# Setup reordered and five empty edge tiles not gathered in a two-layer graph network on one Trainium2 core

## The chip, the cores and the metric

The program runs on one core of one Trainium2 chip (trn2). TensorE (PE) multiplies matrices, VectorE (DVE) and ScalarE (ACT) work element by element, GpSimd (POOL) issues the gathers, SyncE (SP) issues nearly all other transfers, and 16 DMA engines carry out what these queues hold. The metric is device time in microseconds (us) of one execution, lower is better.

## The reference, cut to what matters

Two message-passing layers run over the same 200000 edges between 6250 nodes of 160 features (64 scalars, 32 vectors of 3). The destinations are sorted, and denser at small numbers. Each layer does this (layer 0 shown; layer 1 has five message parts instead of four, and a gate behind it):

```python
x1s, x1v = ...                       # node features through small weights, scaled by node attributes
weight = silu(edge_length_embedded @ W_fc1) @ W_fc2
gs, gv = x1s[edge_src], x1v[edge_src]            # one row of 160 numbers per edge
mid0a = w0 * gs * e_s
mid0b = w3 * (einsum('euc,ec->eu', gv, e_v) / SQRT3)
mid1a = w1[:, :, None] * gs[:, :, None] * e_v[:, None, :]
mid1b = w2[:, :, None] * gv * e_s[:, :, None]
agg = segment_sum(edge_feat, edge_dst, num_segments=n) / 4
...                                  # agg through small weights, plus a self term
x = layernorm(x + layer(x))
```

## The kernel before, in words

**Tiles.** An edge tile is 128 edges, a group (`GE`) four tiles, a body (`GPB`) four groups. 200000 edges are padded to 392 groups in 98 bodies, 200704 slots. The padding is 704 slots, five and a half tiles, and lies at the end: group 390 has one and a half padded tiles, and all of group 391 is padding. `lay_out` on the host gives the padded edges source row 0 and zero attributes, so their gathers fetch row 0 of the table 128 times each and their messages are zero. Nodes are 50 tiles of 128.

**Phases.** Five follow one another, each a block at whose end all engines meet: setup (`setup_phase`), edges of layer 0 (`edge_phase`), nodes of layer 0, edges of layer 1, nodes of layer 1. In setup all node tiles are multiplied with the first weights and stored to `table0`, which the gathers of layer 0 read. The gathers can therefore start only when setup is over.

**The edge phase.** POOL issues one indirect DMA for each tile (`gather`, L542), four for a group, into `rows[j]`, j being the group's place in its body. There are four such buffers, so from the second body on a group's gathers wait until the sums of the group four earlier are done (`sum_done`). `gathered[j]` grows by 16 with each tile landed; SP's index loads and DVE's messages wait on it. PE makes hidden values (L587) and edge weights (L600), DVE the messages (L800 to L808), ACT the scaled match matrices (L571), PE the sums over destinations (L607), DVE adds a window of 40 destinations to `sums` (L736). For a group whose destinations span more than 40 nodes there is an extra loop; with this input no group needs it, before or after. PE's order in a body is written out: hidden values of group g, weights of g-1, sums of g-2.

**Setup.** For each node tile k, PE does four matmul instructions' worth of work into one of five PSUM banks (`project`, L288 and L289), ACT scales one half into `h0` (L253), and DVE adds the other half (`add_c`, L324), which raises `h_ready`. PE can be at most five tiles ahead of DVE. `h0` has room for 40 tiles, so ACT's tile 40 waits until the first ten are stored (`first_out`). Between the tiles DVE does small work at written-out places: the lowest and highest destination of each group (`lowest` after tile 13, which waits for `dst_by_group` to land; `highest` after 17), derived integers up to `table_entries` after tile 38, and after the last tile `relative` (L387), which needs `lo_all`. `lo_all` is made by SP: it writes `lo_i` to DRAM (L199), and reads it back broadcast to all partitions (L202). SP's queue is in order: loads of x and weights, `dst_tile`, `l2`, `l3`, the index tiles, then six stores of node rows (`STORES` 0 to 10, 20, 30, 40, 46, 50), with the small transfers between them. ACT's first scaling of weights comes after tile 24 and waits for all of `OTHERS`.

## Time and profile before

| | before |
|---|---|
| median of 3 runs | 4147.22 us (4146.08 to 4151.31) |
| the profiled execution | 4158.72 us |
| its span, first to last instruction | 4157.0 us, mean granted TensorE clock 0.988 |
| PE / ACT / POOL / DVE busy | 3299.3 / 2898.8 / 3019.7 / 2369.4 us |
| setup, until POOL's first gather | 0 to 51.5 us |
| edges of layer 0 | to about 2026 us |
| nodes of layer 0 | to about 2112 us |
| edges of layer 1 | to about 4088 us |
| nodes of layer 1 | to 4157 us |

The profiled execution's time has 1.7 us around its span, and is 11.5 us above the median of the plain runs. A row of the timeline gives the start, the duration, the engine, the line, the operation, and in brackets how long the engine had been idle before it and what ended that. Idle time of an engine that is not the bound costs nothing.

### The profile page before, as it was taken

The page shows a single profiled execution, that of the slowest core. Times are in us where ns is not written, and L with a number is a line of the kernel's source. Part 1 is how long each engine was busy: PE and PEld are TensorE (multiplying, and loading weights), DVE is VectorE, ACT ScalarE, POOL GpSimd, SP SyncE. Part 2 cuts the span into 40 slices and gives each one's busy share as a digit, 9 for nine tenths or more (in the row PEclk, how much of TensorE's full clock was granted, in tenths as well). Part 3 has the DMA queues.
Part 4 walks back from the last instruction along what each step waited for, and adds up shares of the span by engine and source line. Part 5 has one row for each costly group of instructions (what it writes and reads, how often), then busy time and mean ns, then how long its engine had stood idle before and what let it go on. Part 6 is the DMA issues. An engine that isn't in the chain of part 4 may idle for free. (4 is left out here: it accounts for less than half of the span.)

```text
span 4157.0 us, 230556 instructions
## 1 busy us (share of the span) xinstructions
PE 3299.3 (79%) x91130; PEld 2543.6 (61%) x91131; DVE 2369.4 (57%) x6461; ACT 2898.8 (70%) x12105; POOL 3019.7 (73%) x3206
## 2 busy tenths in 40 slices
PE   7788888888777777777888888888878777777776
PEld 6666666666555555555766666666656565655656
DVE  5555555555444444444556666666666666666666
ACT  6666666666666666666477777777778777777776
POOL 5777777777777777777457777777777777777771
PEclk9999999999999999999999999999999999999998
DMA  5333333333222222222243434434333333333333
GB/s 154 83 83 82 85 82 83 82 82 85 73 72 73 72 73 72 72 73 72 77 131 105 107 104 107 107 104 107 104 105 98 93 94 96 93 96 94 93 96 107
DMA packets 361825, 382.01 MB, mean 92 GB/s; under 512 B 173617, under 2 KB 282997, under 8 KB 361662
## 3 DMA queue, kind: packets, MB, share of 16 engines
q0 software_dynamic: 150528, 257.10, 24.2%
q1 hardware_dynamic: 209936, 122.14, 10.4%
q10 hardware_dynamic: 1296, 1.91, 0.2%
q8 instruction: 39, 0.64, 0.1%
q14 instruction: 26, 0.21, 0.0%
HBM read 357.10 MB, written 23.76 MB: 92 GB/s over the span
## 5 line engine op out<-in xcount | busy, mean ns | idle before, releaser
L542 POOL DMA_INDIRECT e_rows<-scratch_table,k_index x3136 | 2972.7, 948 | 997.4 <-issue 900.6
L571 ACT ACTIVATE e_match<-e_match,e_attr 128x40 f32<-128x40 f32 x10976 | 2476.7, 316 | 0.0
L607 PE MATMUL e_sum<-e_match,e_msg 128*32 128x40 f32 (+1 forms) x81536 | 1438.0, 215 | 707.1 <-DVE e_msg L805 362.5
L607 PEld LDWEIGHTS e_sum<-e_match,e_msg 128*32 128x32 f32 x81536 | 1294.1, 111 | 1024.4 <-DVE e_msg L808 396.7
L800 DVE TENSOR_TENSOR e_msg<-e_w,e_rows 128x512 f32<-128x512 f32 x784 | 542.2, 692 | 1681.8 <-DMA e_rows<-scratch_table,k_index 1643.4
L564 ACT ACTIVATE e_hidden<-e_h 100x512 f32<-100x512 f32 (+1 forms) x784 | 384.7, 491 | 1138.0 <-PE e_h L587 1134.7
L600 PE MATMUL e_w<-k_fc,e_hidden 100*128 100x192 f32 (+1 forms) x6272 | 1025.5, 365 | 1.0 <-issue 1.0
L600 PEld LDWEIGHTS e_w<-k_fc,e_hidden 100*128 100x128 f32 (+1 forms) x6272 | 807.2, 189 | 348.1 <-issue 330.4
L587 PE MATMUL e_h<-e_inputs,k_fc 128*100 128x512 f32 (+1 forms) x1568 | 708.7, 534 | 116.6 <-issue 59.3
L803 DVE TENSOR_TENSOR e_msg<-e_w,e_rows 128x384 f32<-128x384 f32 x784 | 429.0, 547 | 0.0
L805 DVE TENSOR_TENSOR e_msg<-e_w,e_rows 128x384 f32<-128x384 f32 x784 | 429.0, 547 | 0.0
L587 PEld LDWEIGHTS e_h<-e_inputs,k_fc 128*100 128x100 f32 (+1 forms) x1568 | 216.7, 177 | 200.5 <-issue 152.0
L702 DVE TENSOR_TENSOR e_match<-e_misc,k_dst_rel 128x160 f32<-128x160 f32 x788 | 248.8, 316 | 2.1 <-issue 0.7
L736 DVE TENSOR_TENSOR sums<-sums,e_sum 128x160 f32 x784 | 242.9, 310 | 9.3 <-PE e_sum L607 8.5
L807 DVE TENSOR_TENSOR e_msg<-e_w,e_rows 128x384 f32<-128x384 f32 x392 | 214.2, 547 | 0.0
L808 DVE TENSOR_TENSOR e_msg<-e_w,e_rows 128x384 f32<-128x384 f32 x392 | 213.9, 546 | 0.0
L791 DVE TENSOR_TENSOR e_match<-e_misc,e_match 128x160 f32<-128x160 f32 x392 | 123.6, 315 | 0.0
L779 DVE COPY e_e_kept<-e_attr 128x48 f32<-128x48 f32 x392 | 81.7, 209 | 6.5 <-issue 3.6
L865 POOL MEMSET sums<- 128x512 f32 (+1 forms) x50 | 26.4, 528 | 59.1 <-PE m_agg L937 59.1
L903 ACT ACTIVATE m_yT<-m_tr 128x256 f32<-128x256 f32 x50 | 19.2, 386 | 47.9 <-PE m_tr L944 47.9
L778 DVE COPY e_misc<-e_attr 128x48 f32<-128x48 f32 x196 | 40.5, 207 | 10.3 <-DMA e_attr<-in_edge_attr 1.2
L1066 ACT ACTIVATE f_post<-f_pre 128x64 f32<-128x64 f32 x50 | 12.4, 248 | 31.4 <-DVE f_pre L1100 31.4
(130 smaller groups left out, 1032.7 us busy)
## 6 DMA issues: line engine op xcount, KB each, us to landing
e_rows<-scratch_table,k_index POOLq DMA_INDIRECT x3136
e_inputs<-in_inputs SPq DMA_DIRECT2D x196, 256.0 KB
e_attr<-in_edge_attr SPq DMA_DIRECT2D x392, 24.0 KB
e_inputs<-in_inputs SPq DMA_DIRECT2D x196, 40.0 KB
e_xb<-in_xT SPq DMA_DIRECT2D x50, 128.0 KB
scratch_yT<-m_yT SPq DMA_DIRECT2D x10, 640.0 KB, 4.6
e_xb<-scratch_yT SPq DMA_DIRECT2D x50, 128.0 KB
k_index<-in_src SPq DMA_DIRECT2D x396, 4.0 KB, 5.4
```

What stands on the lines that cost most here:

```text
L542: pool.indirect_dma_start(out=rows[j][:, t, :], out_offset=None, in_=table_dram, in_offset=bass.IndirectOffsetOnAxis(ap=index[k][:, c:c + ...
L564: nc.scalar.activation(hidden[j % 2][:, :], ps_h[0:layer.hid, 0:layer.group_cols], ACT.Silu, scale=layer.silu_scale).then_inc(silu_done, 1)
L571: last = nc.scalar.activation(match[j][:, t, c, :], match[j][:, t, 4, :], ACT.Copy, scale=attr[q][:, e0 + t, e:e + 1])
L587: nc.tensor.matmul(ps_h[0:layer.hid, 0:n], w[f"fc1_{L}"][:, :], inputs[j // 2][:, (j % 2) * n:(j % 2) * n + n], start=True, stop=True).the ...
L600: last = nc.tensor.matmul(ps_w[j % 2][:, c0:c0 + n], hidden[j % 2][k * h:k * h + k, u * P:(u + 1) * P], fc2[k * h:k * h + k, :], start=Tru ...
L607: return nc.tensor.matmul(out[32 * g:32 * g + 32, c0:c0 + n, :], m[:, f:f + 32], m5[:, which:which + n, :], start=first and opens, stop=en ...
L702: return nc.vector.tensor_tensor(into[:, :, 4, :], iota_t, rel_of(g).unsqueeze(2).broadcast_to([P, TPG, WIN]), ALU.is_equal)
L736: nc.vector.tensor_tensor(at, at, window, ALU.add).then_inc(added, 1)
L800: nc.vector.tensor_tensor(m[:, :, 0:128].rearrange("p t (k n) -> p t k n", k=2), wt[:, :, 0:128].rearrange("p t (k n) -> p t k n", k=2), r ...
L803: nc.vector.tensor_tensor(comps(m[:, :, 128:224]), w_v(128), comps(r[:, :, 64:160]), ALU.mult)
L805: last = nc.vector.tensor_tensor(comps(m[:, :, 224:320]), w_v(160), comps(r[:, :, 64:160]), ALU.mult)
L807: nc.vector.tensor_tensor(comps(m[:, :, 320:416]), w_v(192), comps(r[:, :, 64:160]), ALU.mult)
```

## The change

**Empty tiles.** `lay_out` moves the 704 padded slots to the first body: two whole tiles at the front of group 0, one at the front of each of groups 1 to 3, and 64 slots more in group 0. In the first body POOL skips these five tiles, in both layers; DVE clears their places in `rows` once, before the first match matrices, and its first messages wait for that (`cleared`). Everything that waits on `gathered[j]` waits for a smaller count (`- 16 * EMPTY[j]`). The last bodies hold real edges only. All other work on the empty tiles is still done.

**Setup.** The two reductions over destinations are cut into quarters (98x512 each) and put after tiles 24 to 27 and 28 to 31; the work that follows from them moves to tiles 29 to 39. `relative` moves from the end to after tile 41, `add_centre` from 45 to 44. On PE `count_extras` moves from tile 35 to 39, `centre` from 41 to 42. On SP the first store of rows comes before `dst_tile`, `l2`, `l3` and the index tiles, and `lo_all` directly behind the write of `lo_i`, ahead of the store of tiles 30 to 39.

```diff
+EMPTY = (2, 1, 1, 1)
@@ setup, SP
             for name in OTHERS:
                 sp.dma_start(w[name][:, :], d[name]).then_inc(weights_in, 16)
+            store(0)
             sp.dma_start(dst_tile[:, :], d["dst_tile"]).then_inc(dtile_in, 16)
...
-            for c in range(len(STORES) - 1):
+            for c in range(1, len(STORES) - 1):
                 store(c)
                 if STORES[c + 1] == 30:
-                    sp.wait_ge(low, 2)
+                    sp.wait_ge(low, GQ + 1)
                     sp.dma_start(d["lo_dram"].rearrange("(p q) -> p q", q=GQ), lo_i[:, :]).then_inc(lo_out, 16)
-                if STORES[c + 1] == 40:
                     sp.wait_ge(lo_out, 16)
                     sp.dma_start(lo_all[:, :], d["lo_dram"].rearrange("(a g) -> a g", a=1).broadcast_to([P, G])).then_inc(lo_in, 16)
-                    sp.wait_ge(grp, 12)
+                if STORES[c + 1] == 40:
+                    sp.wait_ge(grp, 11)
                     sp.dma_start(d["tab_dram"].rearrange("(p q) c -> p q c", q=GQ), entries[:, :, :]).then_inc(tab_out, 16)
@@ setup, PE
-                if k == 35:
+                if k == 39:
                     count_extras()
-                if k == 41:
+                if k == 42:
                     centre()
@@ setup, DVE
-            def lowest():
+            def lowest(q):
                 dve.wait_ge(dst_in, 16)
-                nc.vector.tensor_reduce(lo_f[:, :], dst_by_group[:, :, :], mybir.AxisListType.X, ALU.min).then_inc(low, 1)
+                nc.vector.tensor_reduce(lo_f[:, q:q + 1], dst_by_group[:, q, :], mybir.AxisListType.X, ALU.min).then_inc(low, 1)
+
+            def highest(q):
+                nc.vector.tensor_reduce(hi_f[:, q:q + 1], dst_by_group[:, q, :], mybir.AxisListType.X, ALU.max).then_inc(high, 1)
...
-                if k == 13:
-                    lowest()
-                if k == 17:
-                    highest()
-                if k == 25:
+                if k in (24, 25, 26, 27):
+                    lowest(k - 24)
+                if k in (28, 29, 30, 31):
+                    highest(k - 28)
+                if k == 29:
                     lowest_kept()
...
-                if k == 38:
+                if k == 39:
                     table_entries()
-                if k == 45:
+                if k == 41:
+                    relative()
+                if k == 44:
                     add_centre()
...
             nc.vector.tensor_copy(w["iota"][:, :], iota_i[:, :]).then_inc(rel_made, 1)
-            relative()
             dve.wait_ge(rel_made, 2)
@@ edge phase
                 if later:
+                    landed = [GATHERED * i - 16 * EMPTY[j] for j in (2 * q, 2 * q + 1)]
...
-                        sp.wait_ge(gathered[j], GATHERED * i)
+                        sp.wait_ge(gathered[j], landed[j - 2 * q])
...
-                for t in range(TPG):
+                for t in range(EMPTY[j] if first else 0, TPG):
...
-                dve.wait_ge(gathered[j], GATHERED * i + GATHERED)
+                dve.wait_ge(gathered[j], GATHERED * i + GATHERED - 16 * EMPTY[j])
+                if isinstance(i, int):
+                    dve.wait_ge(cleared, GPB)
...
+            for j in range(GPB):
+                nc.vector.memset(rows[j][:, 0:EMPTY[j], :], 0.0).then_inc(cleared, 1)
             for g in range(AHEAD):
                 match_group(g, match[g]).then_inc(matched, 1)
@@ lay_out
+    slot = np.full(EPAD, -1)
+    free = np.ones(EPAD, bool)
+    for g in range(GPB):
+        free[g * GE:g * GE + EMPTY[g] * P] = False
+    free[EMPTY[0] * P:EPAD - EDGES - sum(EMPTY[1:]) * P] = False
+    slot[free] = np.arange(EDGES)
```

## Rows read from the trace of the kernel before

**Rows 1.** Page, costliest groups: count, busy us and mean ns, idle before and its releaser.

```profile
L542 POOL DMA_INDIRECT e_rows<-scratch_table,k_index x3136 | 2972.7, 948 | 997.4 <-issue 900.6
```

**Rows 2.** Timeline of POOL at the start of layer 0: start us, us, instruction, idle before.

```profile
51.49 1.10 POOL L542 DMA_INDIRECT e_rows<-scratch_table,k_index  x1 [30.05 <-POOLq L108]
52.89 0.95 POOL L542 DMA_INDIRECT e_rows<-scratch_table,k_index  x1 [0.30 <-issue]
...
65.45 0.95 POOL L542 DMA_INDIRECT e_rows<-scratch_table,k_index  x1 [0.31 <-issue]
```

**Rows 3.** Timeline of POOL at the start of layer 1.

```profile
2112.83 0.95 POOL L542 DMA_INDIRECT e_rows<-scratch_table,k_index  x1 [11.60 <-POOLq L832]
```

**Rows 4.** Timeline, POOL and DVE at the end of layer 0's edges.

```profile
2004.80 0.95 POOL L542 DMA_INDIRECT e_rows<-scratch_table,k_index  x1 [0.30 <-issue]
...
2007.33 0.69 DVE L800 TENSOR_TENSOR e_msg<-e_w,e_rows 128x512 f32<-128x512 f32 x1 [2.72 <-DMA e_rows<-scratch_table,k_index]
...
2013.32 0.69 DVE L800 TENSOR_TENSOR e_msg<-e_w,e_rows 128x512 f32<-128x512 f32 x1 [3.44 <-DMA e_rows<-scratch_table,k_index]
...
2014.82 0.95 POOL L542 DMA_INDIRECT e_rows<-scratch_table,k_index  x1 [0.30 <-issue]
...
2020.44 0.69 DVE L800 TENSOR_TENSOR e_msg<-e_w,e_rows 128x512 f32<-128x512 f32 x1 [4.82 <-DMA e_rows<-scratch_table,k_index]
```

**Rows 5.** Timeline, POOL and DVE at the end of layer 1's edges.

```profile
4068.61 0.69 DVE L800 TENSOR_TENSOR e_msg<-e_w,e_rows 128x512 f32<-128x512 f32 x1 [1.77 <-DMA e_rows<-scratch_table,k_index]
...
4076.11 0.95 POOL L542 DMA_INDIRECT e_rows<-scratch_table,k_index  x1 [0.30 <-issue]
...
4081.68 0.69 DVE L800 TENSOR_TENSOR e_msg<-e_w,e_rows 128x512 f32<-128x512 f32 x1 [3.75 <-DMA e_rows<-scratch_table,k_index]
```

**Rows 6.** Table by stretch: length, POOL busy, PE clock, DMA share, GB/s.

```profile
2000.00:2010.00 10.00, 7.56 (x9) 1.00 0.24 66
...
2015.00:2020.00 5.00, 0.77 (x1) 0.50 0.66 44
```

**Rows 7.** Timeline of DVE at the start of layer 0.

```profile
51.01 0.91 DVE L690 MEMSET e_inputs<- 128x1024 f32 x1 [1.21 <-PEq L108]
...
62.23 0.69 DVE L800 TENSOR_TENSOR e_msg<-e_w,e_rows 128x512 f32<-128x512 f32 x1 [6.22 <-PE e_w L600]
...
66.28 0.32 DVE L736 TENSOR_TENSOR sums<-sums,e_sum 128x160 f32 x1 [0.27 <-PE e_sum L607]
```

**Rows 8.** Timeline of PE at the start of layer 1.

```profile
2122.62 2.13 PE L607 MATMUL e_sum<-e_match,e_msg 128*32 128x120 f32 x128 [0.40 <-DVE e_msg L808]
```

**Rows 9.** Timeline of DVE in setup.

```profile
22.39 2.29 DVE L334 TENSOR_REDUCE lo_f<-dst_by_group 98x4 f32<-98x2048 int32 x1 [4.17 <-DMA dst_by_group<-in_dst_by_group]
24.59 1.25 DVE L324 SCALAR_TENSOR_TENSOR h<-s_psn,k_attr,h 128x160 f32<-128x160 f32 x4
...
46.81 0.38 DVE L324 SCALAR_TENSOR_TENSOR h<-s_psn,k_attr,h 128x160 f32<-128x160 f32 x1 [0.16 <-ACT h L253]
47.36 0.38 DVE L324 SCALAR_TENSOR_TENSOR h<-s_psn,k_attr,h 128x160 f32<-128x160 f32 x1 [0.17 <-ACT h L253]
...
48.02 1.78 DVE L387 SCALAR_TENSOR_TENSOR k_dst_rel<-dst_tile_i,lo_all 128x1568 f32<-128x1568 int32 x1
```

**Rows 10.** Timeline of PE in setup: its longest pause.

```profile
25.02 1.01 PE L288 MATMUL s_psn<-k_node_v,s_xv 128*128 128x192 f32 x2 [4.91 <-DVE h L324]
```

**Rows 11.** Table by stretch: PE, PEld, DVE, ACT, POOL busy, PE clock, DMA share, GB/s.

```profile
25.00:30.00 5.00, 4.98 (x18) 4.98 (x19) 4.29 (x8) 1.49 (x4) 0.00 (x0) 0.50 1.03 306
```

**Rows 12.** Timeline of SP's queue in setup: start of issuing and its duration.

```profile
36.14 1.00 SPq L199 DMA_DIRECT2D scratch_lo_dram<-lo_i  x1
...
41.78 1.03 SPq L202 DMA_DIRECT2D lo_all<-scratch_lo_dram  x1
...
47.77 0.87 SPq L181 DMA_DIRECT2D scratch_table<-h  x2
```

**Rows 13.** DMA view, busy tenths in 40 slices of 30 to 38 us (0.2 us each).

```profile
DMA  9999999999999831000000010010007999999999
```

More of the change, by code:

```diff
@@ L51 @@
 INDEX_BUFFERS = 4
+EMPTY = (2, 1, 1, 1)
+assert 0 <= EPAD - EDGES - sum(EMPTY) * P <= (TPG - EMPTY[0]) * P
 assert BODIES % 2 == 0 and NT % 2 == 0 and INDEX_BUFFERS == 4
@@ L481, in load @@
                 if later:
+                    landed = [GATHERED * i - 16 * EMPTY[j] for j in (2 * q, 2 * q + 1)]
+                    if not isinstance(i, int):
+                        for value in landed:
+                            sp.compute_val(value)
                     for j in (2 * q, 2 * q + 1):
-                        sp.wait_ge(gathered[j], GATHERED * i)
+                        sp.wait_ge(gathered[j], landed[j - 2 * q])
                     sp.dma_start(index[k][:, :], d["src"][:, bass.ds((2 * i + q + 2) * STEP, STEP)]).then_inc(index_in[k], 32)
@@ L533, in gather @@
                 k = 2 * parity + j // 2
+                first = isinstance(count, int) and not parity
                 if not isinstance(count, int):
@@ L1215, in lay_out, with in_slots @@
     r["attr"] = by_partition(padded(np.concatenate([a["node_vec1"], a["node_vec1_n2"], a["node_vec1_n3"]], 1), NPAD))
[L1216 to L1217 removed]
+    slot = np.full(EPAD, -1)
[4 more added lines that the diff above has]
+    slot[free] = np.arange(EDGES)
+    following = np.minimum.accumulate(np.where(slot < 0, EDGES, slot)[::-1])[::-1]
+    def in_slots(v):
+        return np.where((slot >= 0).reshape((-1,) + (1,) * (v.ndim - 1)), v[following], 0).astype(v.dtype)
+    r["src"] = by_partition(padded(in_slots(a["src"]), EPAD + 2 * STEP * P))
+    dst = a["dst"][following]
     r["dst_tile"] = by_partition(dst)
     r["dst_by_group"] = dst.reshape(GP, GQ, GE)
[L1220 removed]
+    e = in_slots(a["edge_attr_4"])
     r["edge_attr"] = by_partition(np.concatenate([e, e[:, 1:3]], 1))
[L1222 to L1224 removed]
+    r["inputs0"] = in_slots(a["edge_attr_10"]).T.copy()
+    r["inputs1"] = in_slots(a["edge_attr_64"]).reshape(G, 2, 2, P, NB1).transpose(1, 4, 0, 2, 3).reshape(2 * NB1, EPAD // 2)
     L0 = {k[7:]: v for k, v in a.items() if k.startswith("L0_gnn_")}
```

44 lines of the change are left out of this document (19 added, 25 removed).

## The prediction

> **What bounds the kernel now.** I read the costliest groups first, then the timeline of POOL, then what the other engines wait for, and the setup last. The reader should see in [rows 1] that 3136 gathers cost 948 ns each and that the pause ahead of nearly each has no releaser but POOL's own issuing. The timelines give the distance: in layer 0 the first gather starts at 51.49 and the last of 1568 at 2014.82 [rows 2, 4], which is 1963.33 / 1567 = 1.253 us for each; in layer 1 it is (4076.11 - 2112.83) / 1567 = 1.253 us [rows 3, 5]. So POOL issues without a break for 3926 of 4157 us. DVE waits for the rows of a group before nearly each first message operation (2.72 and 1.77 us in the rows shown) [rows 4, 5], so everything behind POOL has room: in each edge phase the end is set by POOL's start, plus the number of gathers times 1.253 us, plus the way from the last gather to the last sum. What shortens the program is an earlier start, fewer gathers, or a shorter tail. The change touches all three.
>
> **Part 1, five gathers fewer in each layer.** 5 x 1.253 = 6.27 us for each layer, on the path, provided that POOL finds no new wait. It meets one new point: its first body now has 11 gathers instead of 16, and the next one, for group 4, waits for the sums of group 0. In layer 0 it wants to start where the twelfth gather stood, at 65.45 [rows 2]; DVE's add of these sums, released by PE, starts at 66.28 [rows 7]. The sums of group 0 hang on the inputs load, the weights and a PE at 1.2 GHz, not on the gathers: DVE had idled 6.22 us for PE's weights before its first message [rows 7]. So they come no earlier, and POOL waits about 66.28 - 65.45 = 0.83 us. Bounds: 0.3 us if the semaphore reaches POOL well ahead of DVE's start, 1.5 if it takes longer. In layer 1 the twelfth gather stands at 2112.83 + 11 x 1.253 = 2126.6, and the sums of group 0 run 2122.62 to 2124.75 [rows 3, 8]: no wait. The later groups of the first body come 4 x 1.253 = 5.0 us apart for POOL, about what PE needs in its start with the extra base matmuls; I take nothing, with 1 us as the upper bound. Together: 6.27 - 0.83 = 5.4 us in layer 0 and 6.3 us in layer 1.
>
> DVE's four clears of `rows` (320 and 3 x 160 columns) cost by the memset of 1024 columns in 0.91 us about 0.3 + 3 x 0.2 = 0.9 us. They sit behind the clears that the first inputs load waits for, and inside the 6.22 us in which DVE idles for PE [rows 7], so I cost them at nothing; without that cover it would be 0.9 us a layer. The shorter counts on `gathered` need some register work on SP and DVE; both idle over a microsecond a group [rows 4], so nothing again.
>
> One thing could slow POOL: its first gather took 1.10 us instead of 0.95, and the next started 1.40 us after it, while DVE was clearing [rows 2, 7]. Four clears more could repeat that, at most 4 x 0.15 = 0.6 us a layer. The Trainium skill (SBUF — State Buffer, section Who interferes with whom) says that on trn2 a DVE instruction with at most one SBUF input outside the two-port modes does not contend with GpSimd, which a clear is; by that rule the clears cost POOL nothing and the 0.15 us is a first gather's own. I take nothing.
>
> **Part 2, the tail after the last gather.** In the steady part DVE starts on a group 1.58 us after the end of its last gather: 2007.33 - (2004.80 + 0.95) in layer 0 [rows 4], and 4068.61 - (4076.11 - 8 x 1.253 + 0.95) = 1.57 us in layer 1 [rows 5]. For group 390, with one and a half padded tiles, it is 2013.32 - (2004.80 + 4 x 1.253 + 0.95) = 2.56 us, and for group 391, all padding, 2020.44 - 2015.77 = 4.67 us; in layer 1 it is 4081.68 - 4077.06 = 4.62 us [rows 4, 5]. The growth goes with the number of tiles whose 128 rows are all row 0: 3.1 us for 5.5 tiles. The table by stretch agrees: in 2015 to 2020 the DMA engines are busy 0.66 of the time and move 44 GB/s, in 2000 to 2010 0.24 and 66 GB/s [rows 6]. A transfer of equal rows takes several times longer. After the change the last groups are real edges, so I expect the steady 1.6 us, 3.1 us less in layer 0 and 3.0 in layer 1. Bounds: nothing, if it is the end of the phase rather than the padding that makes the landing late, and another 2.5 us a layer if PE's clock stays up (below). The 64 padded slots that remain are in group 0, whose rows are awaited by nobody for long.
>
> **Part 3, setup.** POOL starts 51.49 - 47.77 = 3.72 us after SP issues the last store of rows [rows 2, 12], and that follows the last tile (47.36 + 0.38) [rows 9]. DVE ends with `relative` at 49.80 [rows 9], close behind. So the question is when tile 49 is done.
>
> Removed: DVE waits 4.17 us for the destinations, then reduces for 2.29 us [rows 9], and PE stands still for 4.91 us from 20.11 and then runs at 1.2 GHz [rows 10, 11], 4.5 tiles in 5 us instead of one in 0.55 us [rows 9, 11]. Without the wait, tile 19 starts on PE 5.1 us sooner, and by tile 24 another 5 x 0.52 = 2.6 us is won: 7.7 us. Added: eight quarter reductions of 2.29 / 4 = 0.57 us, each beside an `add_c` of 1.25 / 4 = 0.31 us [rows 9], make 0.88 us a tile against 0.55: 8 x 0.33 = 2.6 us back. ACT's wait for the weights after tile 24 comes earlier too and may cost 1 to 2 us. So tile 41 could be done some 3.5 to 5 us earlier, at about 37 to 38 us.
>
> There DVE now meets `relative`, and the wait for `lo_all` has nine tiles' worth of work queued behind it: `add_c` 42 to 49, `add_centre`; PE stops after tile 46, as it has five banks, and SP's stores of tiles 40 to 49 wait for DVE. When does `lo_all` land? SP writes `lo_i` behind the store of tiles 20 to 29. The DMA engines have work without a break up to 32.8 us, then pause to 36.0, when that store begins [rows 13]. In the new order the store can start as soon as the others are done, so its 800 KB, at the 306 GB/s of [rows 11] 2.7 us, are through at 35.5, and `lo_i` lands at about 36.9. SP stands in a wait until then, with the stores behind it. `lo_all` took 5.5 us from the start of its issue at 41.78 to landing at the latest by 48.02 [rows 9, 12], with 800 KB of store ahead of it; without these 3.3 us remain: it lands at about 40.2. `relative` then takes 1.78 us, to 42.0. Tile 42 ends at 42.4, PE restarts with tile 47, and tile 49 is through PE, ACT and DVE at about 42.4 + 0.7 + 0.4 + 2 x 0.55 + 0.4 = 45.0, against 47.74. Setup gains 2.7 us. Bounds: 4.8 us, if `lo_all` is there in time; a loss of 1, if it lands as late as 44.
>
> On that wait the Trainium skill (DMA: Bandwidth & Descriptors, section Queues, rings and completion order) says that a DMA's semaphore increment lands only after every earlier write of the same engine. By that, `lo_i` cannot be reported before the store ahead of it is written, however small it is, which speaks against putting SP's wait directly behind it. No row of before shows it alone, since SP waited for other things there; without that rule the wait would be over near 34 and setup would gain the 4.8 us.
>
> **The sum.** 5.4 + 6.3 (gathers) + 3.1 + 3.0 (tails) + 2.7 (setup) = 20.5 us. The node phases start earlier and are otherwise the same. Against the profiled execution: 4158.7 - 20.5 = 4138.2, span 4136.5. Against the median: 4147.2 - 20.5 = 4126.7 us.
>
> **The rivals.** *Clock stays up at the ends* (0.12). In 2015 to 2020 PE is granted 0.50 [rows 6], since it idles for the late rows. If the shorter pause spares it that, the last sums (about 1.1 us a layer) and the first node tiles (about 2.6 us) run at 2.4 GHz: 4.8 us more, 4121.9. Against it: the pause between the last two groups remains 5.0 us apart for about 3 us of work.
>
> *The tail stays* (0.12). Late landing belongs to the end of the phase: 4147.2 - 14.4 = 4132.8 us. Against it: less traffic there should land sooner, and group 390 lies between.
>
> *Setup gives nothing* (0.12): `lo_all` as late as 43, 4129.4 us.
>
> *The start absorbs the gathers of layer 0* (0.06): each of the groups 0 to 3 holds POOL up, 4147.2 - 15.1 = 4132.1 us. With the tail and setup rivals together the gain is 6.3 us, 4140.9, within 0.2% of before (0.04).
>
> *Slower, by a dearer gather* (0.03). The place is POOL's issuing: the loop is new code beside new neighbours, and its price of 1.253 us a gather is paid 3126 times. The gain of 20.5 us is eaten at 6.6 ns more a gather, and from 9.3 ns more (0.7%) the kernel is slower by over 0.2%; at 12 ns it is 4164 us. For it: nothing but that the margin is thin. Against it: both layers have 1.253 to the last digit, with real and with equal rows [rows 2 to 5].
>
> **How the numbers follow.** The forecast has 0.51. The predicted time is 4126.7. The range reaches down to 4119 (clock and full setup gain, partly together) and up to 4134 (the tail or the start rival with a little loss in setup), which leaves about 0.1 on each side. A change of 0.2%, 8.3 us, is about what a measurement of this kernel can tell from none. Faster by more: 0.93, within: 0.04, slower: 0.03.
>
> **What would show it.** Gathers x3126 at 948 ns; distance of first to last gather 1562 x 1.253 us plus under 1 us in layer 0, and 1562 x 1.253 us in layer 1; one POOL wait for PE's sums near the twelfth gather; DVE's last L800 about 1.6 us after the last gather's end in both layers; the first gather at 48.8 us; PE without its 4.91 us pause at tile 19, but with one at tile 47; DVE waiting for `lo_all` ahead of L387 for 2 to 3 us. A first gather after 51.5 would sink part 3, last L800 still 4.6 us late would sink part 2, and a mean distance above 1.26 us the whole.

## The result and the profile after

| | before | after |
|---|---|---|
| median | 4147.22 us | 4139.57 us (4137.1 to 4144.73, 21 runs) |
| ratio | | 0.9981, 95% interval 0.9974 to 0.9987 |
| profiled execution, its span | 4158.72, 4157.0 us | 4138.21, 4136.5 us |

The kernel is 7.6 us faster (0.19%, from 0.13 to 0.26%), where 20.5 us were forecast: 4139.6 lies above the forecast of 4126.7 and above its range. The two profiled executions differ by the forecast 20.5 us almost exactly. That agreement is luck: two differences that have nothing to do with each other add up to it, as shown below.

The page of after, costliest groups, the line that answers to [rows 1]:

```profile
L552 POOL DMA_INDIRECT e_rows<-scratch_table,k_index x3126 | 2954.9, 945 | 998.8 <-issue 886.1
```

Ten gathers are gone, and the mean of one is 945 ns instead of 948. Timeline of POOL of after, at the start of layer 0, at its end, and in the first bodies of layer 1 (answers to [rows 2 to 5]):

```profile
49.42 1.10 POOL L552 DMA_INDIRECT e_rows<-scratch_table,k_index  x1 [28.00 <-POOLq L110]
50.82 0.94 POOL L552 DMA_INDIRECT e_rows<-scratch_table,k_index  x1 [0.31 <-issue]
...
64.88 0.94 POOL L552 DMA_INDIRECT e_rows<-scratch_table,k_index  x1 [1.86 <-PE e_sum L617]
...
2003.31 0.95 POOL L552 DMA_INDIRECT e_rows<-scratch_table,k_index  x1 [0.30 <-issue]
...
2099.92 0.95 POOL L552 DMA_INDIRECT e_rows<-scratch_table,k_index  x1 [11.63 <-POOLq L846]
...
2114.05 0.94 POOL L552 DMA_INDIRECT e_rows<-scratch_table,k_index  x1 [0.68 <-PE e_sum L617]
...
2125.24 0.94 POOL L552 DMA_INDIRECT e_rows<-scratch_table,k_index  x1 [1.52 <-PE e_sum L617]
...
2136.45 0.94 POOL L552 DMA_INDIRECT e_rows<-scratch_table,k_index  x1 [1.50 <-PE e_sum L617]
...
2149.31 0.94 POOL L552 DMA_INDIRECT e_rows<-scratch_table,k_index  x1 [3.03 <-PE e_sum L617]
...
4058.19 0.95 POOL L552 DMA_INDIRECT e_rows<-scratch_table,k_index  x1 [0.30 <-issue]
```

The usual pause is 0.30 us. The four waits in layer 1 are 0.38 + 1.22 + 1.20 + 2.73 = 5.5 us longer than it: POOL, five gathers ahead, waits for PE's sums. DVE and PE at the ends of the edge phases, and what the barrier behind them (L434) shows, timeline and source view of after (answer to [rows 4, 5]):

```profile
2005.96 0.69 DVE L812 TENSOR_TENSOR e_msg<-e_w,e_rows 128x512 f32<-128x512 f32 x1 [2.77 <-DMA e_rows<-scratch_table,k_index]
...
2010.23 0.32 DVE L746 TENSOR_TENSOR sums<-sums,e_sum 128x160 f32 x1 [2.42 <-PE e_sum L617]
2013.48 0.06 DVE L1006 MEMSET m_eps<- 128x1 f32 x1 [2.93 <-PEq L434]
...
4061.94 0.69 DVE L812 TENSOR_TENSOR e_msg<-e_w,e_rows 128x512 f32<-128x512 f32 x1 [2.99 <-DMA e_rows<-scratch_table,k_index]
```

```profile
L434 POOLq EVENT_SEMAPHORE  x4: 17/17/17, 2013.2 to 4068.2; - x4
...
L434 POOLq DRAIN  x2: 20368/21173/21978, 1991.2 to 4047.7; - x2
...
L434 DVEq DRAIN  x2: 17/20/24, 2010.8 to 4068.1; - x2
```

A DRAIN is an engine's wait for its own work to be through, ahead of the barrier; a row gives the shortest, median and longest in ns, and the starts of the first and last in us. POOL's in layer 0 lasts 21.98 us from 1991.2 and ends at 2013.2, when the barrier opens.

Setup of after, timelines of DVE and of SP's queue (answer to [rows 9, 12]):

```profile
40.40 1.79 DVE L391 SCALAR_TENSOR_TENSOR k_dst_rel<-dst_tile_i,lo_all 128x1568 f32<-128x1568 int32 x1 [2.89 <-DMA lo_all<-scratch_lo_dram]
...
44.91 0.38 DVE L327 SCALAR_TENSOR_TENSOR h<-s_psn,k_attr,h 128x160 f32<-128x160 f32 x1 [0.16 <-ACT h L256]
```

```profile
31.51 1.42 SPq L202 DMA_DIRECT2D scratch_lo_dram<-lo_i  x1
36.50 0.33 SPq L204 DMA_DIRECT2D lo_all<-scratch_lo_dram  x1
...
45.33 0.91 SPq L183 DMA_DIRECT2D scratch_table<-h  x2
```

**Where the 20.5 us between the two profiles lie.** From the starts of first and last gathers:

| stretch | before | after | difference |
|---|---|---|---|
| to the first gather | 51.49 | 49.42 | 2.1 |
| first to last gather, layer 0 | 1963.33 | 1953.89 | 9.4 |
| last gather to first of layer 1 | 98.01 | 96.61 | 1.4 |
| first to last gather, layer 1 | 1963.28 | 1958.27 | 5.0 |
| last gather to the end | 80.85 | 78.30 | 2.5 |

In the long undisturbed parts the gathers of before are 1.2528 us apart (1.2526 in layer 1), those of after 1.2496 (1.2499). The edits touch no instruction in these parts. 1562 x 0.0032 = 5.0 us of layer 0 and 1562 x 0.0027 = 4.2 us of layer 1 are this difference in distance, which group 1 below shows to be one of executions and not of edits. Without it layer 0 gained 4.4 us, layer 1 0.8, and the edits together about 11 us.

### The profile page after: what moved, and what is told of

Read it like the earlier page. It is cut to its first block and busy times, and to the rows that moved or that the text cites. A ratio compares the mean times of both kernels' runs of the same rounds, so it can differ in the third digit from the quotient of the medians.

```text
span 4136.5 us, 230757 instructions
## 1 busy us (share of the span) xinstructions
PE 3309.1 (80%) x91130; PEld 2547.6 (62%) x91131; DVE 2370.1 (57%) x6475; ACT 2897.3 (70%) x12105; POOL 3001.8 (73%) x3196
## 5 line engine op out<-in xcount | busy, mean ns | idle before, releaser
L597 PE MATMUL e_h<-e_inputs,k_fc 128*100 128x512 f32 (+1 forms) x1568 | 713.3, 537 | 116.4 <-issue 63.7
L980 DVE SCALAR_TENSOR_TENSOR nodes<-m_agg,k_masked,nodes 128x160 f32<-128x160 f32 x50 | 19.2, 384 | 25.7 <-PE m_agg L951 25.1
```

Of the source, the lines that this page charges most:

```text
L597: nc.tensor.matmul(ps_h[0:layer.hid, 0:n], w[f"fc1_{L}"][:, :], inputs[j // 2][:, (j % 2) * n:(j % 2) * n + n], start=True, stop=True).the ...
```

## The experiments

Each group below ran on one chip beside the kernel before, whose median was 4151.5, 4156.3, 4150.8 and 4150.9 us for groups 1 to 4; ratios are to it, each with its 95% interval. "Distance" is the mean time between gathers in the long parts, "waits" the sum of POOL's pauses above the usual one in a layer.

**Group 1: both kernels again, and each half of the change alone.** The first two runs are the kernels as they are.

> The kernel before, unchanged, for its trace on the same chip as the others. Theory A (the trace that the prediction was made from had dearer gathers than usual): the mean distance of two gathers is about 1.250 us instead of 1.2529, and the span about 4147. Rival B (the distance is a property of the kernel before, and the change makes a gather 3 ns cheaper): the distance is 1.2529 again.

> The changed kernel, unchanged, beside the others. Theory A: the distance of two gathers in the steady part is the same as in the run of before on this chip, about 1.250 us; gain over before about 8 to 11 us. POOL waits for sums in the start of layer 0 (about 1.8 us in all) and of layer 1 (about 6 us). Rival B: the distance is 3 ns less than in the run of before.

```diff
 # setup only: EMPTY, the shorter counts and the layout of edges stay as before
-                for t in range(EMPTY[j] if first else 0, TPG):
+                for t in range(TPG):
```

> Only the setup part of the change; all tiles are gathered as before. If the setup alone is worth what the first gather shows: first gather at 49.4 instead of 51.5 us, gain 2.1 us, nothing else changed. Rival (part of it is lost behind): first gather at 49.4, gain under 1 us.

```diff
 # empty tiles only: lowest(), highest(), relative() and the stores as before
-                if k == 41:
-                    relative()
```

> Only the empty tiles at the front; setup as before. Theory (POOL's starts absorb most of the five gathers, and POOL's own end sets the end of layer 0's edges): gain 5 to 9 us, last DVE message of both layers 1.7 to 2.8 us after the end of the last gather, POOL waits of about 1.8 us in the start of layer 0 and about 6 us in layer 1. The recorded prediction's steps would give 5.4 + 6.3 + 6.1 = 17.8 us.

| | ratio | first gather | layer 0 | layer 1 | distance | span |
|---|---|---|---|---|---|---|
| before | 0.9999 (0.9990 to 1.0008) | 51.58 | 1960.33 | 1961.28 | 1.2509 | 4150.6 |
| after | 0.9978 (0.9969 to 0.9987) | 49.92 | 1954.75 | 1960.03 | 1.2502 | 4140.4 |
| setup only | 0.9999 (0.9990 to 1.0008) | 49.50 | 1958.43 | 1959.62 | 1.2498 | 4146.2 |
| empty tiles only | 0.9977 (0.9968 to 0.9986) | 51.09 | 1954.71 | 1960.99 | 1.2511 | 4142.4 |

On one chip the same program before has a distance of 1.2509, not 1.2528, and spans 6.4 us less. The distance goes with the execution and the chip, not with the edits: the setup-only kernel, with all 3136 gathers, has the lowest of the four. The empty tiles bring 4151.5 - 4142.6 = 8.9 us, where the forecast's terms for them add up to 17.8. So most of the miss is in that half.

The setup edit alone doesn't move the median; 2 us are below what the interval of 0.0009 can tell. Its first gather comes 2.1 us earlier here (51.58 to 49.50), and 1.2 us beside the empty tiles (51.09 to 49.92). Executions differ by as much: the first gather starts at 49.97 to 52.96 in the five profiles with the old setup and at 49.42 to 51.81 in the nine with the new one unaltered, 51.4 against 50.4 in the mean.

Where the empty tiles are in body 0, even this is given back in layer 0. The gather for group 4, which waits for the sums of group 0, starts at 65.29 in the kernel with the empty tiles only and at 65.38 in after. PE starts 1.1 us sooner in after (first `e_h` at 53.56 against 54.68), but stays at half the clock for longer. Table by stretch (length; PE, PEld, DVE, ACT, POOL busy; PE clock; DMA share, GB/s) of empty tiles only, two rows, then of after:

```profile
51.09:61.00 9.91, 5.63 (x10) 2.97 (x11) 3.78 (x15) 4.82 (x19) 7.72 (x8) 0.50 0.39 97
61.00:65.00 4.00, 3.96 (x93) 3.08 (x92) 3.23 (x8) 4.00 (x19) 2.84 (x3) 1.00 0.29 68
```

```profile
49.92:62.30 12.38, 8.05 (x14) 4.31 (x15) 5.11 (x18) 6.85 (x27) 9.61 (x10) 0.50 0.37 91
```

The sums of group 0 start at 63.65 and 63.74, so POOL waits 0.28 us in the one and 1.55 in the other. In the two kernels of group 3 whose third pair of `e_h` already runs at the full clock (0.59 us each instead of 1.06), the remedies together and the doubled warm-up, that wait is 0.5 and 0.7 us.

**Group 2: tail, place of the empty tiles, warm-up, `relative`.**

```diff
-    r["src"] = by_partition(padded(a["src"], EPAD + 2 * STEP * P))
+    src = padded(a["src"], EPAD + 2 * STEP * P)
+    src[EDGES:EPAD] = a["src"][:EPAD - EDGES]
+    r["src"] = by_partition(src)
```

> The kernel before, with one thing changed in the data alone: the 724 or so slots behind the last edge, whose messages are zero, now name different source rows instead of all naming row 0. No instruction changes. Theory (the late landing at a layer's end comes from tiles in which all 128 descriptors read one row, and the phase's end is then set by POOL's drain, not by the landing): the wait of the last L800 of each layer for its rows falls from 4.6-4.7 us behind the end of the last gather to 1.6-1.9 us; POOL's drain behind the last gather's start shortens from 10.2 to about 9.85 us; the first copy of the next phase comes 10.1 us behind the last gather's start instead of 10.9-11.0 in layer 0, and 10.2 to 11.3 us instead of 12.6-12.8 in layer 1. Start of the first gather unchanged at 51.5. So 0.8 and about 1.7 us, 2.5 in the span; the median of the rounds shows 0 to 4 us, ratio 0.9990 to 1.0000. Rival (the lag is the depth of the queue, whatever rows it reads): the last L800 still waits 4.6 us, the drain stays at 10.2, the span is that of the kernel before.

The slots are the 704 of the padding. Timeline of this kernel (before with distinct rows in the padded tiles), POOL and DVE at the end of layer 0, and its barrier in the source view:

```profile
2015.76 0.95 POOL L542 DMA_INDIRECT e_rows<-scratch_table,k_index  x1 [0.30 <-issue]
2018.32 0.69 DVE L800 TENSOR_TENSOR e_msg<-e_w,e_rows 128x512 f32<-128x512 f32 x1 [2.76 <-DMA e_rows<-scratch_table,k_index]
```

```profile
L429 POOLq EVENT_SEMAPHORE  x4: 17/17/17, 2026.0 to 4085.6; - x4
...
L429 POOLq DRAIN  x2: 20800/21539/22278, 2003.6 to 4064.5; - x2
...
L429 DVEq DRAIN  x2: 17/20/24, 2023.4 to 4085.4; - x2
```

DVE starts 2018.32 - 2016.71 = 1.61 us behind the last gather's end, not 4.67; in layer 1 it is 2.80, as in after. Equal rows were the cause of the late landing, all of it in layer 0 and 1.8 of 3.0 us in layer 1. But in layer 0 DVE is through at 2023.4, and the next phase is released at 2026.0, when POOL's drain has ended, 2003.6 + 22.28 - 2015.76 = 10.1 us after the start of its last gather. I had expected the drain to shorten to 9.85; it stayed. Of 3.1 us of landing only 0.5 came through in layer 0 (first copy of the node phase 10.46 us behind the last gather, 10.93 in the repeat of before), and 2.0 in layer 1 (10.62 against 12.57). Ratio 0.9997 (0.9987 to 1.0006).

```diff
 # the empty tiles are those of body 50 = AT, not of body 0
-                for t in range(EMPTY[j] if first else 0, TPG):
+                for t in range(TPG):
+                    if empty and t < EMPTY[j]:
+                        continue
 ...
+            for parity in range(2):
+                for j in range(GPB):
+                    gather(16 * AT, [GPB * AT + (o - GPB + 1) for o in range(2 * GPB)], parity, j, parity == 0)
```

> The setup of the changed kernel, and five empty tiles that are not gathered, as there, but in body 50 of 196 (groups 200 to 203) instead of body 0; the slots that they leave keep the rows of the body before, with messages of zero. No memset of rows. Theory (in body 0 POOL runs into PE's late start and gives the five gathers back; in steady state PE's sums are ready 12 us ahead of POOL's need): POOL never waits for e_sum longer than 0.5 us in either layer, each layer's stretch from first to last gather is 3126 gather distances less nothing, that is 5.0 x 1.25 = 6.3 us shorter than with all 3136 - so 1954.4 less nothing in layer 0 and 1954.4 in layer 1 at a distance of 1.2500 (layer 1 was 1958.3 to 1960.0 with the empties in body 0); the first gather near 49.5; tails as in the changed kernel. Span 4133 to 4136 beside the 4140.3 of the changed kernel on this chip; median ratio to the kernel before 0.9964 (0.9955 to 0.9972), against 0.9978 for the changed kernel. Rival (a jump of POOL by 6.3 us is answered later by another engine, PE or the loads on SP's queue, wherever it is put): waits of together 5 to 6 us appear behind body 50, and the ratio stays 0.9978.

This is body 50 of the 98. Layer 0 kept all five: 1956.25 us at a distance of 1.2523 is 1562 x 1.2523 = 1956.1 and no wait. Layer 1 gave back 5.6 us, but at another place. POOL and PE of this kernel around its gather 805, timeline, and what SP's queue waited for:

```profile
3116.92 0.94 POOL L558 DMA_INDIRECT e_rows<-scratch_table,k_index  x1 [4.30 <-PE e_sum L629]
```

```profile
3110.41 1.22 PE L609 MATMUL e_h<-e_inputs,k_fc 128*128 128x256 f32 x2 [7.08 <-DMA e_inputs<-in_inputs]
```

```profile
SPq L519 <- DVE e_self_t L745: 15.2, 1, 15.2
```

Between the two loops of layer 1 SP waits 15.2 us to store the last `self_t`, and the loads of body 50 stand behind it on SP. Before and after have the same row (PE waits 6.97 and 6.91 us for these inputs there), and POOL waits 0.3 to 1.5 us behind it. So PE is 7 us late just where POOL had jumped ahead. Ratio 0.9977 (0.9968 to 0.9986).

```diff
-            for c in range(WARM_UP):
+            for c in range(WARM_UP if L == 0 else 0):
```

> The changed kernel without the five warm-up multiplications ahead of layer 1's first matmul (they write nothing that is read). Theory (POOL's waits for e_sum in the first bodies of layer 1, about 6 us together, are PE's late start, of which the warm-up is 2.4 us): the first e_h of layer 1 starts about 2.4 us earlier behind the first gather, the waits fall from 6 to about 3 or 4 us, and the stretch from layer 1's first to its last gather shrinks from 1958.3-1960.0 to about 1956-1957.5 at the same distance between gathers. Rival (the clock decides: without the warm-up the first real matmuls run at half clock for longer): the start of the first matmul is earlier but the sums of group 10 to 13 are no earlier, waits 6 us or more, the stretch unchanged or longer.

The waits of layer 1's first bodies fell to nothing, more than the 2.4 us of the warm-up. They are 4.0 to 6.0 us in the seven profiles with the warm-up and the empty tiles in body 0 (4.0 in the next kernel, on this chip). 1958.38 us at a distance of 1.2527 is 1956.7 + 1.7, and 1.5 of these stand between the loops. The same gather as the one for which after waits 3.03 us (its layer 1 starts at 2105.91), timeline:

```profile
2149.85 0.94 POOL L552 DMA_INDIRECT e_rows<-scratch_table,k_index  x1 [0.30 <-issue]
```

Ratio 0.9973 (0.9964 to 0.9983).

```diff
-                if k == 41:
-                    relative()
 ...
             nc.vector.tensor_copy(w["iota"][:, :], iota_i[:, :]).then_inc(rel_made, 1)
+            relative()
```

> The changed kernel with DVE's formation of dst_rel (1.79 us, ahead of it 2.89 us of waiting for lo_all, both in the middle of the last row tiles) put behind the last tile again. Theory (that wait and that instruction are what keeps the last store of rows back, and the first gather follows that store by 4.1 us): the last row tile is added at 41 to 42.5 instead of 45.3, the last store is issued by 43, the first gather starts at 45.5 to 47 instead of 49.4, 2.5 to 4 us gained in the span; ratio to the kernel before 0.9970 (0.996 to 0.9978). Rival (the first gather waits for something else that ends then, the store's landing behind the stores before it or ScalarE's copies): the first gather stays within 1 us of 49.4 and the ratio at 0.9978.

First gather 49.82, against 50.08 and 51.02 in the other two kernels of this chip with the new setup: the rival was right. The last tile was added by 44.95, not at 41 to 42.5, since the last tiles come through PE and ACT one in 0.55 us (ACT 0.40, and 0.15 of waiting for PE), whatever DVE does; and SP then stood behind the read of the table of windows. Timeline of SP's queue and its waits:

```profile
42.78 0.89 SPq L183 DMA_DIRECT2D scratch_table<-h  x2
45.83 0.24 SPq L210 DMA_DIRECT2D k_table<-scratch_tab_dram  x1
46.12 0.87 SPq L183 DMA_DIRECT2D scratch_table<-h  x2
```

```profile
SPq L210 <- DMA scratch_tab_dram<-entries: 2.1, 1, 2.1
```

Ratio 0.9974 (0.9964 to 0.9985).

**Group 3: after again, the remedies together, and two controls.**

> The changed kernel unaltered, beside the next ones on one chip. Ratio to the kernel before 0.9978 (0.9969 to 0.9987) as on the other chips; POOL's waits at the start of layer 1 together 4 to 6.5 us. The mean distance between gathers, which was 1.2498 to 1.2512 us on one chip and 1.2524 to 1.2528 on another, shows whether this chip is one or the other; either way it is the same for all four kernels of this chip within 0.0008.

```diff
 # no warm-up in either layer, relative() last, and the read of the table behind the stores
-                if STORES[c + 1] == 46:
-                    sp.wait_ge(tab_out, 16)
-                    sp.dma_start(w["table"][:, :, :], d["tab_dram"].rearrange("(a g) c -> a g c", a=1)).then_inc(tab_in, 16)
+            sp.wait_ge(tab_out, 16)
+            sp.dma_start(w["table"][:, :, :], d["tab_dram"].rearrange("(a g) c -> a g c", a=1)).then_inc(tab_in, 16)
```

> The changed kernel with three edits: no warm-up multiplications in either layer, dst_rel formed after the last row tile, and the read of the table of windows issued after the last store of rows instead of ahead of it (with dst_rel late the last store had waited 2.1 us behind that read). Theory (warm-up and PE's pauses cost layer 1 its five gathers, 6 us; the read on SP's queue costs the start 0.9 us): waits of layer 1's first bodies under 0.5 us together against 4 to 6.5; the first gather 0.6 to 1.5 us earlier; waits of layer 0 unchanged at the 12th gather (that group's sum is ahead of the warm-up), 0.2 less at the 20th; span 5 to 7.5 us below the changed kernel on this chip, ratio to the kernel before 0.9963 (0.9954 to 0.9973). Rival (the two traces compared so far were of different chips, and the waits of layer 1 move by themselves): waits of 4 us or more remain in layer 1, ratio 0.9976.

```diff
 # before, without the warm-up of layer 1
-            for c in range(WARM_UP):
+            for c in range(WARM_UP if L == 0 else 0):
```

> The kernel before without the five warm-up multiplications in layer 1. Theory (they are 2.4 us of PE's late start, which in the kernel before is hidden, as all 16 first tiles of a body are gathered and POOL does not reach PE's sums): no change, each layer's stretch the same, span and median within 1 us of the kernel before, ratio 1.0000 (0.9990 to 1.0010). Rival (the warm-up costs or saves time by itself, whatever POOL does): ratio 0.9993 or lower, or slower by the same.

```diff
-            for c in range(WARM_UP):
+            for c in range(WARM_UP if L == 0 else 2 * WARM_UP):
```

> The changed kernel with ten warm-up multiplications in layer 1 instead of five, 4.8 us instead of 2.4. Theory (POOL waits for PE's start, and what delays PE there delays the gathers one for one once they are late): the waits of layer 1's first bodies grow from 4-6.5 us by 2.4 us, to 7 to 9, and its stretch from first to last gather by as much. Rival (the waits come from PE's pauses alone, of which the warm-up hides a part): waits 4 to 6.5 us as before.

| | ratio | first gather | waits, first bodies of layer 1 | span |
|---|---|---|---|---|
| after | 0.9979 (0.9970 to 0.9989) | 50.23 | 5.8 | 4138.5 |
| remedies together | 0.9962 (0.9948 to 0.9976) | 48.13 | 2.45 | 4133.1 |
| before, no warm-up in layer 1 | 0.9998 (0.9989 to 1.0008) | 49.97 | 0 | 4148.1 |
| after, warm-up doubled | none, one execution | 51.81 | 6.0 | 4143.9 |

The warm-up costs nothing in before, where POOL doesn't reach PE's sums, and costs in after. The remedies left a wait of 2.45 us where under 0.5 was expected, and brought the first gather 2.1 us forward instead of 0.6 to 1.5. Doubling the warm-up did not add its 2.2 us: PE had made them up by group 8, whose `e_h` starts 43.8 us after the layer's first gather, against 43.7 in the repeat of after. This does not show that its duration doesn't count. The doubled kernel was granted 0.99 of the clock from 7.2 to 12.8 us behind that gather, the repeat 0.50, and it was 1.7 us ahead by the sums of group 1, before its warm-up. The timeline of PE in after (its layer 1 starts at 2099.92) and in the kernel without the warm-up of layer 1 (2105.91), the `e_h` of groups 6 and 8:

```profile
2131.72 0.69 PE L597 MATMUL e_h<-e_inputs,k_fc 128*128 128x256 f32 x2 [2.37 <-issue]
...
2143.32 0.69 PE L597 MATMUL e_h<-e_inputs,k_fc 128*128 128x256 f32 x2 [2.52 <-issue]
```

```profile
2134.65 0.69 PE L597 MATMUL e_h<-e_inputs,k_fc 128*128 128x256 f32 x2 [2.00 <-issue]
...
2143.99 0.69 PE L597 MATMUL e_h<-e_inputs,k_fc 128*128 128x256 f32 x2
```

The last pause of 2.5 us is gone with the warm-up. A pause of 1.9 to 3.0 us stands there in all thirteen profiles whose layer 1 has a warm-up, and in none of the four without. In ten of the thirteen a stretch of 3.4 us or more at half the clock stands at the pause or behind it, in none of the four. Table by stretch of after, behind the pause, and of the kernel without the warm-up, equally far into the layer:

```profile
2143.90:2147.30 3.40, 3.40 (x70) 2.55 (x73) 1.24 (x3) 3.17 (x15) 1.89 (x2) 0.52 0.29 76
```

```profile
2149.90:2153.30 3.40, 3.25 (x134) 2.65 (x124) 3.26 (x8) 3.09 (x15) 2.79 (x3) 1.00 0.36 83
```

These pauses have no releaser and stand in PE's first pass through the loop and at its first return to the top alone. The DMA view shows what they follow. A queue that it calls `instruction`, q8, moves 16 KB at a time. One such transfer runs from 2140.29 to 2141.32 in after, and PE resumes at 2143.32. DMA view of after, 2140 to 2141.5:

```profile
q8 instruction: 1, 0.02, 4.3%
```

In all 17 profiles each pause of PE without a releaser above 0.55 us, 10 to 60 us into layer 1, ends 1.3 to 1.8 us after such a transfer, and the one ahead of group 8 ends 1.98 to 2.04 us after it. So PE most likely waits for its own instructions there. No run changes those transfers alone.

**Group 4: duration or place of the warm-up, and the empty tiles with SP's wait out of the way.**

```diff
-                nc.tensor.matmul(ps_h[:, 0:256], w["ident"][:, :], w["fc2_1"][:, :], start=True, stop=True)
+                nc.tensor.matmul(ps_h[:, 0:256 if L == 0 else 16], w["ident"][:, :], w["fc2_1"][:, 0:256 if L == 0 else 16], start=True, stop=True)
```

> The changed kernel, whose five warm-up multiplications in layer 1 are 16 columns wide instead of 256: as many instructions at the same places, about 0.6 to 1.1 us instead of 2.4. Theory A (its time counts): POOL's waits in the first bodies of layer 1 fall from 5.7-5.9 us together to 2 to 4.5. Theory B (its place in the program counts, since PE's pauses on the first pass sit at fixed instructions): the pause of 2.2 to 3.0 us ahead of the fifth e_h pair behind the warm-up stays, the waits stay at 5 to 6 us; without the warm-up that pause was gone in both kernels.

```diff
 # empty tiles in body 50, and:
             if L == 1:
                 store_self(NT - 1)        # now behind the second loop of SP, no longer between the two
```

> As the kernel with the empty tiles in body 50, with one edit more: the store of the last e_self_t of layer 1, for which SP waited 15.2 us with the loads of body 50 behind it, comes after the last body's loads. Theory (the jump was given back because e_inputs came 7 us late to PE, behind that store): no wait of POOL above 0.5 us near gather 804, and less than 1 us together in layer 1; layer 1's stretch from first to last gather is 1562 distances and 0 to 1 us, that is 5 us shorter than with the store where it was (1562 x 1.2500 = 1952.5, or 1956.5 at 1.2525); ratio to the kernel before 0.9964 (0.9955 to 0.9974) against 0.9977. Rival (POOL's jump is answered by another engine anyway): waits of 4 us or more remain behind gather 800.

> The kernel of the run before it with dst_rel formed after the last row tile, the read of the table issued after the last store of rows, and no warm-up multiplications. Theory (these edits act at the start, 1.3 to 2 us, and the warm-up has nothing to hide or give where all tiles of body 0 are gathered): first gather 1.3 to 2 us earlier, no waits in either layer above 0.5 us, span 1 to 3 us below the run before it, ratio to the kernel before 0.9959 (0.9949 to 0.9969). Rival (the edits don't add): ratio 0.9964 or above.

Timeline of PE in the kernel with the narrow warm-up, and POOL in it:

```profile
2121.36 1.29 PE L681 MATMUL e_h<-k_fc,k_ident 128*128 128x16 f32 x10 [1.31 <-issue]
...
2144.70 1.21 PE L597 MATMUL e_h<-e_inputs,k_fc 128*128 128x256 f32 x2 [2.31 <-issue]
```

```profile
2152.01 0.94 POOL L552 DMA_INDIRECT e_rows<-scratch_table,k_index  x1 [4.13 <-PE e_sum L617]
```

Half the duration, as many instructions: the pause stays, and the waits are 1.6 + 0.2 + 3.8 = 5.6 us. For the pause that is theory B. For the waits it is less clean, as PE was also at half the clock for 6.8 us around that pause, from 41.6 us into the layer, against 3.4 us in the repeat of after. (Its ratio of 0.9973, 0.9963 to 0.9984, can't be told from that of after.)

With the store of `self_t` behind the loop, all ten gathers come through. First and last gather of layer 1, timeline of that kernel:

```profile
2100.31 0.95 POOL L558 DMA_INDIRECT e_rows<-scratch_table,k_index  x1 [11.64 <-POOLq L854]
...
4053.65 0.94 POOL L558 DMA_INDIRECT e_rows<-scratch_table,k_index  x1 [0.30 <-issue]
```

4053.65 - 2100.31 = 1953.34 = 1562 x 1.2506: not one wait in either layer. Ratio 0.9958 (0.9945 to 0.9972), 17.5 us below before. With the three edits of group 3 on top, first gather at 47.19 and ratio 0.9956 (0.9942 to 0.9969), 4132.25 against 4150.87 us: the version that beats both kernels, by 18.6 us over before and by about 0.2% over after, by the ratios to before (after itself did not run on this chip). Its first gather came 3.4 us earlier than in the kernel above, where 1.3 to 2 were expected, and one wait of 0.85 us stands between the loops of layer 1. What those three edits add on top (1.1 us of median) is within the intervals.

## Why the prediction missed

**The sum was made against an execution at the dear end.** The prediction noted that the profiled 4158.72 was 11.5 us above the median and then subtracted the same 20.5 from both. The extra was in the gathers' distance. It weighs little in the terms (5 x 1.253 or 5 x 1.250), so this is not what made the gain too large. But it is why the profiles agree with the forecast and the medians don't.

**Part 1, layer 0** (5.4 us forecast, 4.4 measured, 4.5 in group 1). The mechanism was right, the wait at the twelfth gather under-sized: 1.56 us above the usual pause instead of 0.83, and 0.2 at the twentieth. With the old setup that wait is 0.28 us (empty tiles only), with the new one 0.5 to 1.6 in all kernels that have the empty tiles in body 0. The forecast took PE's start to move with the first gather as a whole; PE's rise to the full clock did not.

**Part 1, layer 1** (6.3 us forecast, 0.8 measured in the two profiles, 0.3 in group 1 with the distance taken out): **the step that failed.** It read "the later groups of the first body come 5.0 us apart for POOL, about what PE needs; I take nothing, with 1 us as the upper bound". Waits of 5.5 us stood there. One row of before, not read then, has the answer. Timeline of PE and POOL of before:

```profile
2155.66 0.69 PE L587 MATMUL e_h<-e_inputs,k_fc 128*128 128x256 f32 x2 [2.20 <-issue]
...
2157.35 2.47 PE L607 MATMUL e_sum<-e_match,e_msg 128*32 128x120 f32 x128
```

```profile
2162.95 0.95 POOL L542 DMA_INDIRECT e_rows<-scratch_table,k_index  x1 [0.30 <-issue]
```

The sums of group 6 end at 2159.82, and POOL wants them at 2162.95, its gather 40, for group 10: 3.1 us of room, where 6.27 were to be taken. I had tested the first reuse (group 4) and taken it for the tightest. The tightest is where PE's pauses on its first pass have added up: 0.96 + 0.45 + 1.67 + 0.64 + 2.20 us. In after the gather for group 10 starts 0.8 us after the end of these sums, so these rows alone say 6.3 - 3.1 + 0.8 = 3.9 us lost. The rest is that the room differs by execution: 1.7 us in the repeat of before, where PE is at half the clock behind the pause, and 1.3 to 4.1 over the six profiles that have the warm-up and gather all of body 0. The same rows of the repeat of before:

```profile
2154.73 2.92 PE L607 MATMUL e_sum<-e_match,e_msg 128*32 128x120 f32 x128
```

```profile
2159.34 0.94 POOL L542 DMA_INDIRECT e_rows<-scratch_table,k_index  x1 [0.31 <-issue]
```

6.3 - 1.7 + 0.8 = 5.4 us, which is what after lost on that chip (5.5).

**Part 2, tails** (3.1 and 3.0 us forecast, 1.4 and 2.5 measured). The landing did what was forecast in layer 0: 2005.96 - 2004.26 = 1.70 us, forecast 1.6; in layer 1 it is 2.80, 1.2 more than forecast. Of the 1.4 us in layer 0 only 0.9 lie between the last gather and the first instruction of the node phase (11.07 and 10.17 us). The step that failed in this part was to let the end of the phase follow the last sum. In layer 0 of after DVE is through at 2010.8, but the barrier opens at 2013.2, when POOL's drain ends (1991.2 + 21.98), 9.84 us after the last gather starts. Before, the landing hid this wait nearly wholly. The distinct-rows run shows the same with no other edit.

**Part 3, setup** (2.7 us forecast, 2.1 measured in these two profiles, 1.1 between the means of all). In the profile of after the steps held: `lo_all` at 40.40 (forecast 40.2), last tile at 45.3 (45.0), first gather at 49.42 (48.8). SP's wait on `lo_i` ended at 36.50 (36.9), not near 34. By the rule of the Trainium skill (DMA: Bandwidth & Descriptors, section Queues, rings and completion order), that an increment lands only behind earlier writes of the same engine, it could not end before the store ahead of it was written. This trace agrees: its DMA engines are nearly full until about 34.4 us, and the wait ends 2.1 us later. No run here separates it from a slow small write. What the forecast left out is that layer 0's start gives the gain back (group 1).

**The clears.** POOL's first gather takes 1.10 us and the next starts 1.40 later in after too, and 1.41 in the run with the empty tiles in body 50, which clears no `rows`. In layer 1 of after the clears run beside the first gathers, and these keep their usual times, timeline:

```profile
2099.65 0.85 DVE L825 MEMSET e_rows<- 128x320 f32 x4
2101.18 0.94 POOL L552 DMA_INDIRECT e_rows<-scratch_table,k_index  x1 [0.30 <-issue]
```

So the clears cost POOL nothing, as the rule of the Trainium skill (SBUF — State Buffer, section Who interferes with whom) has it.

**The rivals.** "Clock stays up" did not happen in layer 0; the table by stretch of after, at its last sums, answers to [rows 6] with the same 0.50:

```profile
2008.00:2013.00 5.00, 1.98 (x76) 1.77 (x68) 0.32 (x1) 0.00 (x0) 0.00 (x0) 0.50 0.02 5
```

In layer 1 it came in part. PE was granted 0.72 of the clock from 4064 to 4068, and its last sums took 2.45 us against 3.43 in before, which about makes up for the landing that is 1.2 us later than forecast. Timeline of PE of after:

```profile
4064.54 2.45 PE L617 MATMUL e_sum<-e_match,e_msg 128*32 128x120 f32 x128 [2.85 <-DVE e_msg L820]
```

"The start absorbs the gathers" was written down for layer 0 alone, at 0.06, and came true in layer 1. "The tail stays" came true in part, by another mechanism than late landing. Together: 20.5 - 5.5 (layer 1) - 1.0 (layer 0) - 2.2 (tails) - 0.6 (setup) = 11.2 us, the part of the profiles' difference that isn't distance. The medians show 7.6 us (5 to 11 by the interval), 9.5 in group 1 and 8.4 in group 3. So the result lies in the case "within 0.2%", which was held to need that layer 0's start, tail and setup all fail; it was layer 1's start and a third of the tails.

## What to carry to other kernels

Before taking instructions from the bottleneck engine, measure its room against every reuse that it passes on the way to the steady state, not the first alone: the smallest of these is what can be taken there, and pauses of the other engines' first passes add up. That room differs by execution, so one trace gives it only roughly. An earlier start is kept only if the engine that the next wait hangs on starts and speeds up earlier too. The same instructions are worth their full price where the room is large (here in mid-layer), once no other queue stalls at that very place. An end of phase has several finishers (last sum, queue, drain): when one is shortened, ask when the next one is through.

## What the runs showed of the hardware

- The distance between gathers is not a constant of the program: 1.2496 to 1.2528 us over 17 profiled executions, mostly by chip (1.2498 to 1.2512 on one, 1.2523 to 1.2528 on another). Over 3126 gathers that is up to 10 us, more than this whole change.
- POOL's drain at the end of an edge phase ended 9.84 or 9.85 us after the start of the last gather in all 12 profiles with the padded tiles gone from the end, and 10.2 to 10.5 us in the 5 with them, whether their rows were equal or distinct. Why it differs wasn't shown.
- A gather of 128 equal rows lands late: 4.67 us behind its issue's end with all four tiles of a group padded, 1.61 with distinct rows in the same slots.
- PE pauses 0.2 to 3.0 us at some instructions of its first pass through the loop of layer 1. Taking out ten instructions ahead of the loop moved or removed the pauses; making them shorter did not. Each pause above 0.55 us ends 1.3 to 2.0 us after a 16 KB transfer of the queue that the profile calls `instruction`.
- At the start of layer 0 PE had half the clock until 9.9 us after the first gather with the old setup, and until 12.4 us with the new one (both in group 1), and the sums of group 0 started at the same time, 63.7 us.
